# One more tile of dequantisation ahead on the vector queue, in a transformer layer with 4-bit FFN weights

## The chip, the cores and the metric

The kernel runs on the 8 cores of one Trainium2 chip. Each core computes one half (1024 tokens) of one of four sequences, with no exchange between cores; the weights are the same for all. The metric is device time in microseconds of the slowest core.

## What is computed

One post-norm layer on x of shape (4, 2048, 2048), hidden size D = 2048, FFN width 8192:

```python
qkv = einsum('bsh,oh->bso', x, w_qkv) + b_qkv          # one head of width 2048
probs = softmax(q @ k.T / sqrt(2048)); context = probs @ v
x = layernorm(x + context @ w_out.T + b_out)
w_up   = ((w_up_q   - 7.5) * repeat(w_up_scale,   64, axis=1)).T
w_down = ((w_down_q - 7.5) * repeat(w_down_scale, 64, axis=1)).T
x2 = relu(x @ w_up + b_up + x @ up_lora_a @ up_lora_b)           # rank 16
x  = layernorm(x + x2 @ w_down + b_down + x2 @ down_lora_a @ down_lora_b)
```

The quantised weights arrive as int32, the scales as float32 already repeated to the shape of the weights. The kernel loads both with a cast to bf16 in the transfer.

## The kernel before

All arrays are transposed: features on the 128 partitions, tokens along the free dimension. Every engine has its own queue of instructions, written out by hand (helper `E`), and runs it strictly in the order of the program; a wait holds back all that is behind it on that engine. Transfers are issued by helper `DMA` (L167); the weight loads all go through the queue of POOL.

**Attention** (until about 1400 us). K stays in SBUF, Q and V go through DRAM; the loops at L371 (Q and K) and L406 (V) are the projections. Their first matmul of each group of 16 waits for the input x (`dx`), the weight panel (`dwq`), the small constants (`dpre`) and the eviction by ACT that frees the PSUM bank.

**FFN** (from about 1400 to 2875 us). The width 8192 is cut into NG = 8 groups. A group has an up phase and a down phase.

- Up phase: GS = 8 units of 128 columns. Unit u needs one pair of loads, `load_up(u)` (quantised values `s_uq`, then scales `s_us`, each 128x2048 bf16), one dequantisation `deq_up(u)` on DVE (L743, in place), 2 x 16 matmuls of 512 columns (L792) with one LoRA matmul each (L799), and two ReLU evictions on ACT (L804) into `s_x2`. DVE has nothing else to do here. After a group's 8 units come 16 LoRA matmuls (L818).
- Down phase: 16 keys, `key = gi * 16 + dc`, each for 128 output features. A key needs one pair of loads `load_dn` (`s_dq`, then `s_ds`, each 128x1024 bf16), one `deq_dn(key)` on DVE (L764), 2 x 8 matmuls (L839), one set for each half of the tokens and each into a PSUM bank of its own (bank 2, then bank 3), and two additions on DVE (L847) that add the banks into `s_acc`. The matmuls of a half wait for `deq_dn(key)` and for the addition of the key before, which frees the bank.

Up and down weights have NBUF = 3 buffers each. The loads of unit or key n + 3 are issued by POOL when the last matmul of n is done; there are three units of the next group, and three keys of it, loaded ahead across the borders between phases. Before the change the order on DVE in an up phase is `deq_up(u)` for each u, the first of a group standing behind the last addition of the down phase before. In a down phase it is: `deq_dn(key + 1)`, addition of key (half 0), addition of key (half 1), `deq_dn(key + 2)`, and so on. The last key of a phase dequantises the first key of the next down phase.

Of the kernel before, what the change touches and what calls it, by code (L numbers as in the profile page):

```python
# [23 lines left out]
def build_program(cfg, debug_outputs=False):  # L24
# [17 lines left out]
    GS = min(8, FC)  # L42
# [123 lines left out]
    def DMA(eng, sem, dst, src, waits=()):  # L166
        E(eng, lambda e: e.dma_start(dst, src), waits, inc=sem, inc_by=16)  # L167

    with contextlib.ExitStack() as stack:
# [164 lines left out]
            adn[:, :].rearrange("(c p) r -> p c r", p=128))  # L334
        pre_all = dpre.n

        for dc in range(DC):
            DMA("g", dx, s_xbf[:, dc * T:(dc + 1) * T], xT[dc * 128:(dc + 1) * 128, :])
        dx_all = dx.n

        wqv = [b[:, :].rearrange("p (c o) -> p c o", o=PA) for b in wq_bufs]
# [17 lines left out]
        for p in range(NPAN):  # L359
            buf = wq_bufs[p % 2]  # L360
            for oc in range(PA // 128):
                o_g = p * PA + oc * 128
                if o_g < 2 * D:
                    is_q = o_g < D
                    for (t0, tn) in (TBS if is_q else KTB):
                        bank = evi[0] % 2
                        mm_w = [(dx, dx_all), (dwq[p % 2], pan_dg[p]),
                                (dpre, pre_all), (act, psA_free[bank])]
                        for dc in range(DC):
                            E("t", (lambda e, dc=dc, bank=bank, t0=t0, tn=tn, oc=oc, buf=buf:  # L370
                                    e.matmul(pp[bank][:, 0:tn],  # L371
                                             buf[:, dc * PA + oc * 128: dc * PA + oc * 128 + 128],
                                             s_xbf[:, dc * T + t0: dc * T + t0 + tn],
                                             start=(dc == 0), stop=(dc == DC - 1))),
                              waits=mm_w if dc == 0 else [],
                              inc=pe if dc == DC - 1 else None)
                        pe_mm = pe.n
                        if is_q:
                            par = evi[0] % 2
                            qb = qev_bufs[par]  # L380
                            E("a", (lambda e, bank=bank, tn=tn, qb=qb, o_g=o_g:
                                    e.activation(qb[:, 0:tn], pp[bank][:, 0:tn], AF.Identity,
                                                 bias=s_bq[:, o_g // 128: o_g // 128 + 1])),
                              waits=[(pe, pe_mm), (dqs[par], qev_free[par])], inc=act)
                            psA_free[bank] = act.n
                            DMA("s", dqs[par], q_scr[o_g:o_g + 128, t0:t0 + tn],
                                qb[:, 0:tn], waits=[(act, act.n)])
                            qev_free[par] = dqs[par].n
                        else:
                            hk = (o_g - D) // 128  # L390
                            E("a", (lambda e, bank=bank, t0=t0, tn=tn, hk=hk, o_g=o_g:
                                    e.activation(s_K[:, hk * T + t0: hk * T + t0 + tn],
                                                 pp[bank][:, 0:tn], AF.Identity,
                                                 bias=s_bq[:, o_g // 128: o_g // 128 + 1])),
                              waits=[(pe, pe_mm)], inc=act)
                            psA_free[bank] = act.n
                        evi[0] += 1
                else:
                    hv0 = o_g - 2 * D
                    for tc in range(TC):  # L400
                        bank = evi[0] % 2
                        mm_w = [(dx, dx_all), (dwq[p % 2], pan_dg[p]),
                                (act, psA_free[bank])]
                        for dc in range(DC):
                            E("t", (lambda e, dc=dc, bank=bank, tc=tc, oc=oc, buf=buf:
                                    e.matmul(pp[bank][:, 0:128],  # L406
                                             s_xbf[:, dc * T + tc * 128: dc * T + tc * 128 + 128],
                                             buf[:, dc * PA + oc * 128: dc * PA + oc * 128 + 128],
                                             start=(dc == 0), stop=(dc == DC - 1))),
                              waits=mm_w if dc == 0 else [],  # L410
                              inc=pe if dc == DC - 1 else None)
                        pe_mm = pe.n
                        par = evi[0] % 2
                        qb = qev_bufs[par]
                        E("a", (lambda e, bank=bank, qb=qb:
                                e.activation(qb[:, 0:128], pp[bank][:, 0:128], AF.Copy)),  # L416
                          waits=[(pe, pe_mm), (dqs[par], qev_free[par])], inc=act)
                        psA_free[bank] = act.n
                        DMA("s", dqs[par], v_scr[tc * 128:(tc + 1) * 128, hv0:hv0 + 128],
                            qb[:, 0:128], waits=[(act, act.n)])  # L420
                        qev_free[par] = dqs[par].n
                        evi[0] += 1
            pan_pe_done[p] = pe.n
            if p + 2 < NPAN:
                load_panel(p + 2)
# [315 lines left out]
        def deq_up(u):  # L741
            E("v", (lambda e, u=u:
                    e.scalar_tensor_tensor(uq_bufs[u % NBUF][:, :], uq_bufs[u % NBUF][:, :],  # L743
                                           7.5, us_bufs[u % NBUF][:, :],
                                           ALU.subtract, ALU.mult)),
              waits=[(duq[u % NBUF], up_dg[u][0]), (dus[u % NBUF], up_dg[u][1])],
              inc=dve)
            up_dve[u] = dve.n
# [13 lines left out]
        def deq_dn(key):  # L762
            E("v", (lambda e, key=key:
                    e.scalar_tensor_tensor(dq_bufs[key % NBUF][:, :], dq_bufs[key % NBUF][:, :],  # L764
                                           7.5, ds_bufs[key % NBUF][:, :],
                                           ALU.subtract, ALU.mult)),
              waits=[(ddn[key % NBUF], dn_dg[key][0]), (dds[key % NBUF], dn_dg[key][1])],
              inc=dve)
            dn_dve[key] = dve.n
# [14 lines left out]
        for gi in range(NG):  # L784
            for i in range(GS):
                u = gi * GS + i
                deq_up(u)
                for bi, (t0, tn) in enumerate(TBS):
                    bank = (len(TBS) * u + bi) % 2
                    for dc in range(DC):  # L790
                        E("t", (lambda e, dc=dc, u=u, bank=bank, t0=t0, tn=tn:
                                e.matmul(pp[bank][:, 0:tn], uq_v[u % NBUF][:, dc, :],  # L792
                                         s_xlnb[:, dc * TO + t0: dc * TO + t0 + tn],
                                         start=(dc == 0), stop=False)),
                          waits=([(dve, max(up_dve[u], dve_t1)),
                                  (act, bank_free.get(("upb", bank), 0))]
                                 if dc == 0 else []))
                    E("t", (lambda e, u=u, bank=bank, t0=t0, tn=tn:
                            e.matmul(pp[bank][:, 0:tn],  # L799
                                     s_bupl[:, u * 128:(u + 1) * 128],  # L800
                                     s_t1[:, t0:t0 + tn], start=False, stop=True)),
                      waits=[(dlb, dlb_all)] if u == 0 else [], inc=pe)
                    E("a", (lambda e, i=i, u=u, bank=bank, t0=t0, tn=tn:
                            e.activation(s_x2[:, i * TO + t0: i * TO + t0 + tn],  # L804
                                         pp[bank][:, 0:tn], AF.Relu,
                                         bias=s_bu[:, u:u + 1])),
                      waits=[(pe, pe.n)], inc=act)
                    bank_free[("upb", bank)] = act.n
                up_pe_done[u] = pe.n
                if u + NBUF < GS * NG:  # L810
                    load_up(u + NBUF)
# [17 lines left out]
            for dc in range(DC):  # L829
                key = gi * DC + dc  # L830
                if dc == 0 and gi == 0:
                    deq_dn(key)
                if key + 1 < NG * DC and key + 1 > max(dn_dve, default=-1):
                    deq_dn(key + 1)
                for bi, (t0, tn) in enumerate(TBS):
                    bank = 2 + (len(TBS) * dc + bi) % 2
                    for i in range(GS):
# [145 lines left out]
```

How the kernel before makes its waits and increments, by code:

```python
            def f(eng):  # L887
                for fn, waits, incs in ops[key]:
                    for h, v in waits:
                        eng.wait_ge(h, v)
                    if fn is not None:
                        ins = fn(eng)
                        for h, d in incs:
                            ins.then_inc(h, d)
```

## Time and profile before

| | us |
|---|---|
| median of the runs (2955.37 and 3025.53) | 2990.45 |
| the profiled execution | 3012.69 |
| its span, from first to last instruction, core 3 (the slowest) | 3011.1 |
| spans of the eight cores | 2932.1 to 3011.1 |
| granted TensorE clock, mean, core 3 | 0.874 |

The profiled core's span is taken as the kernel's time, with 1.6 us around it. All the rows further down are of core 3. Times in them are from the start of the span. Attention ends at about 1400 us, the FFN at about 2875 us, and the last layer norm fills the rest. A row of the timeline gives the start and duration of an instruction, or of several of one kind merged, and in brackets how long its engine had been idle and what it had waited for. Sixteen matmuls at L839 are one key.

### The profile page before, as it was taken

Reading aid. Unit: us, or ns where it says so; the run is one execution under the profiler, and the core shown is the slowest. Engines: PE = TensorE matmul, PEld = TensorE weight load, DVE = VectorE, ACT = ScalarE, POOL = GpSimd, SP = SyncE. Lnnn points to the kernel's source line nnn. Section 1 sums busy time; section 2 is a strip of 40 time slices with the busy share of each in tenths; the row PEclk is TensorE's granted clock in tenths of the full one; section 3 lists DMA queues with packets and bytes.
Section 4 is the critical chain, followed back from the end, with each engine's and each line's share of the span. In section 5 each row is a group of like instructions: output and inputs, shape, how many; then the busy total and the mean of one; then the engine's idle time right before and its main releaser. Section 6 shows DMA issues by size and latency. Waiting matters only on the chain.

```text
span 3011.1 us, 31813 instructions; the slowest of 8 cores (2932.1 to 3011.1 us)
## 1 busy us (share of the span) xinstructions
PE 2128.3 (71%) x11856; PEld 1018.3 (34%) x11856; DVE 683.3 (23%) x721; ACT 430.2 (14%) x884; POOL 440.6 (15%) x469
## 2 busy tenths in 40 slices
PE   0899997788678764863757687676777767667862
PEld 0344456777333321321323233232323323223310
DVE  0000000000110123014242241322415123142456
ACT  0122111222221241141100001010000100001022
POOL 2000000000000001001232132212323222121200
PEclk9999999999879876975988899788989889889965
DMA  9563223322416315654999999999999999999812
GB/s 128 87 98 42 39 40 53 50 47 43 86 48 127 70 35 152 131 81 41 104 109 90 81 107 94 92 82 92 95 93 106 81 87 93 75 100 81 81 11 112
DMA packets 729858, 246.12 MB, mean 82 GB/s; under 512 B 597520, under 2 KB 716352, under 8 KB 729696
## 3 DMA queue, kind: packets, MB, share of 16 engines
q0 software_dynamic: 627184, 189.54, 65.3%
q1 hardware_dynamic: 102528, 54.55, 6.6%
q8 instruction: 102, 1.67, 0.2%
q14 instruction: 44, 0.36, 0.0%
HBM read 404.10 MB, written 25.17 MB: 143 GB/s over the span
## 4 chain that ended last, share of the span: by engine, by line
PE 43%; DMA 36%; DVE 7%; issue 5%; ACT 3%; another core or an unknown queue 3%; POOL 2%; DVEq 0%; ACTq 0%; SPq 0%; POOLq 0%
DMA s_us<-sexpu 12%; PE pp L371 11%; DMA s_ds<-sexpd 11%; PE pp L792 8%; PE pp L839 8%; DMA v_scr<-s_qev 7%; PE pp L501 4%; PE pp L634 3%; PE pp L406 3%; PE pp L586 3%; DMA s_wo<-woutT 2%; DVE s_uq L743 2%; DMA s_vp<-v_scr 2%; DVE s_acc L847 1%
## 5 line engine op out<-in xcount | busy, mean ns | idle before, releaser
L792 PE MATMUL pp<-s_xlnb,s_uq 128*128 128x512 bf16 x2048 | 519.3, 412 | 217.1 <-DVE s_uq L743 217.0
L839 PE MATMUL pp<-s_x,s_dq 128*128 128x512 bf16 x2048 | 475.0, 390 | 222.2 <-DVE s_acc L847 200.2
L371 PE MATMUL pp<-s_xbf,s_wq 128*128 128x512 bf16 x1536 | 334.0, 381 | 90.1 <-DMA s_wq<-wqkvT 90.1
L792 PEld LDWEIGHTS pp<-s_xlnb,s_uq 128*128 128x128 bf16 x2048 | 210.9, 104 | 512.1 <-issue 314.0
L839 PEld LDWEIGHTS pp<-s_x,s_dq 128*128 128x128 bf16 x2048 | 199.3, 100 | 497.5 <-issue 286.1
L406 PE MATMUL pp<-s_wq,s_xbf 128*128 128x128 bf16 x4096 | 262.2, 226 | 69.5 <-ACT s_qev L416 68.9
L804 ACT ACTIVATE s_x<-pp,s_bu 128x512 bf16<-128x512 f32 x128 | 88.2, 689 | 1322.9 <-PE pp L799 1322.9
L406 PEld LDWEIGHTS pp<-s_wq,s_xbf 128*128 128x128 bf16 x4096 | 246.4, 101 | 85.3 <-issue 78.4
L743 DVE SCALAR_TENSOR_TENSOR s_uq<-s_uq,s_us 128x2048 bf16<-128x2048 bf16 x64 | 145.4, 2289 | 514.3 <-DMA s_us<-sexpu 514.3
L371 PEld LDWEIGHTS pp<-s_xbf,s_wq 128*128 128x128 bf16 x1536 | 150.8, 98 | 272.9 <-issue 93.3
L764 DVE SCALAR_TENSOR_TENSOR s_dq<-s_dq,s_ds 128x1024 bf16<-128x1024 bf16 x128 | 156.6, 1224 | 331.9 <-DMA s_ds<-sexpd 331.8
L523 DVE TENSOR_REDUCE s_negm<-s_scores 128x1 f32<-128x2048 f32 x8 | 18.3, 2284 | 889.7 <-ACT s_scores L508 784.6
L847 DVE TENSOR_TENSOR s_acc<-pp,s_acc 128x512 f32<-128x512 f32 x256 | 169.4, 685 | 167.9 <-PE pp L839 167.6
L167 POOL DMA_DIRECT2D s_dq<-wdnqT x128 | 112.1, 876 | 521.3 <-PE pp L839 521.3
L167 POOL DMA_DIRECT2D s_uq<-wupqT x64 | 73.2, 1144 | 569.3 <-PE pp L799 569.3
L634 PE MATMUL pp<-s_ctx,s_wo 128*128 128x512 bf16 x512 | 124.1, 408 | 37.5 <-DMA s_wo<-woutT 35.5
L586 PE MATMUL pp<-s_probsT,s_vp 128*128 128x512 bf16 x512 | 120.9, 400 | 39.5 <-DMA s_vp<-v_scr 38.9
L501 PE MATMUL pp<-s_K,s_q 128*128 128x512 bf16 x512 | 120.6, 400 | 21.6 <-DMA s_q<-q_scr 21.6
L167 POOL DMA_DIRECT2D s_wq<-wqkvT x24 | 27.6, 1150 | 635.3 <-PE pp L371 354.6
L167 POOL DMA_DIRECT2D s_ds<-sexpd x128 | 113.2, 884 | 0.0
L416 ACT ACTIVATE s_qev<-pp 128x128 bf16<-128x128 f32 x256 | 69.6, 278 | 261.6 <-DMA v_scr<-s_qev 223.6
L634 PEld LDWEIGHTS pp<-s_ctx,s_wo 128*128 128x128 bf16 x512 | 52.4, 104 | 109.2 <-issue 57.8
(83 smaller groups left out, 990.1 us busy)
## 6 DMA issues: line engine op xcount, KB each, us to landing
s_uq<-wupqT POOLq DMA_DIRECT2D x64, 512.0 KB, 16.8
s_us<-sexpu POOLq DMA_DIRECT2D x64, 512.0 KB, 21.9
s_dq<-wdnqT POOLq DMA_DIRECT2D x128, 256.0 KB, 5.8
s_ds<-sexpd POOLq DMA_DIRECT2D x128, 256.0 KB, 6.4
s_wq<-wqkvT POOLq DMA_DIRECT2D x24, 1024.0 KB, 9.8
s_wo<-woutT POOLq DMA_DIRECT2D x16, 1024.0 KB, 12.0
s_vp<-v_scr SPq DMA_DIRECT2D x16, 1024.0 KB, 7.4
s_xbf<-xT POOLq DMA_DIRECT2D x16, 512.0 KB, 36.6
```

The costliest lines, as they stand in the source:

```text
L167: E(eng, lambda e: e.dma_start(dst, src), waits, inc=sem, inc_by=16)
L371: e.matmul(pp[bank][:, 0:tn], buf[:, dc * PA + oc * 128: dc * PA + oc * 128 + 128], s_xbf[:, dc * T + t0: dc * T + t0 + tn], start=(dc == ...
L406: e.matmul(pp[bank][:, 0:128], s_xbf[:, dc * T + tc * 128: dc * T + tc * 128 + 128], buf[:, dc * PA + oc * 128: dc * PA + oc * 128 + 128], ...
L501: e.matmul(pp[skb][:, 0:kn], q_bufs[qpar][:, hc * QW: hc * QW + 128], s_K[:, hc * T + k0: hc * T + k0 + kn], start=(hc == 0), stop=(hc == ...
L586: e.matmul(pp[bank][:, 0:QBS], vp_v[vpar][:, tc, hh * 128: hh * 128 + 128], probsT_v[:, tc, :], start=(tc == 0), stop=(tc == TC - 1))),
L634: e.matmul(pp[bank][:, 0:QBS], wo_v[wpar][:, hc, oh * 128: oh * 128 + 128], s_ctx[:, hc * QBS:(hc + 1) * QBS], start=(hc == 0), stop=(hc = ...
L743: e.scalar_tensor_tensor(uq_bufs[u % NBUF][:, :], uq_bufs[u % NBUF][:, :], 7.5, us_bufs[u % NBUF][:, :], ALU.subtract, ALU.mult)),
L764: e.scalar_tensor_tensor(dq_bufs[key % NBUF][:, :], dq_bufs[key % NBUF][:, :], 7.5, ds_bufs[key % NBUF][:, :], ALU.subtract, ALU.mult)),
L792: e.matmul(pp[bank][:, 0:tn], uq_v[u % NBUF][:, dc, :], s_xlnb[:, dc * TO + t0: dc * TO + t0 + tn], start=(dc == 0), stop=False)),
L804: e.activation(s_x2[:, i * TO + t0: i * TO + t0 + tn], pp[bank][:, 0:tn], AF.Relu, bias=s_bu[:, u:u + 1])),
L839: e.matmul(pp[bank][:, 0:tn], dq_v[key % NBUF][:, i, :], s_x2[:, i * TO + t0: i * TO + t0 + tn], start=(i == 0), stop=(i == GS - 1))),
L847: e.tensor_add(s_acc[:, dc * TO + t0: dc * TO + t0 + tn], pp[bank][:, 0:tn], s_acc[:, dc * TO + t0: dc * TO + t0 + tn])),
```

## The change

In the projections the wait for `dx` is moved from the front of the list of waits to its end, on the same instruction; `dx_at` is recorded and not used. In the up phase the dequantisation of the units u + 1 and u + 2 is put on DVE's queue ahead of unit u's matmuls, and this goes on across the end of the group, so that the first two units of the next group are dequantised ahead of the down phase's work on DVE. In the down phase `deq_dn(key + 2)` instead of `deq_dn(key + 1)` is put ahead of the two additions of key. The number of buffers, the loads and the conditions on which POOL issues them stay as they are.

```diff
+        dx_at = {}
         for dc in range(DC):
             DMA("g", dx, s_xbf[:, dc * T:(dc + 1) * T], xT[dc * 128:(dc + 1) * 128, :])
+            dx_at[dc] = dx.n
...
-                        mm_w = [(dx, dx_all), (dwq[p % 2], pan_dg[p]),
+                        mm_w = [(dwq[p % 2], pan_dg[p]),
                                 (dpre, pre_all), (act, psA_free[bank])]
...
-                              waits=mm_w if dc == 0 else [],
+                              waits=(mm_w + [(dx, dx_all)]) if dc == 0 else [],
...
                 u = gi * GS + i
-                deq_up(u)
+                if u == 0:
+                    deq_up(u)
+                for u2 in (u + 1, u + 2):
+                    if u2 < GS * NG and u2 <= u + NBUF - 1 and                        u2 > max(up_dve, default=-1):
+                        deq_up(u2)
...
                 if dc == 0 and gi == 0:
                     deq_dn(key)
-                if key + 1 < NG * DC and key + 1 > max(dn_dve, default=-1):
-                    deq_dn(key + 1)
+                for k2 in (key + 1, key + 2):
+                    if k2 < NG * DC and k2 <= key + NBUF - 1 and                        k2 > max(dn_dve, default=-1):
+                        deq_dn(k2)
```

The same edit of the waits is made at L406.

## Rows read from the trace of the kernel before

**Rows 1.** The page: engines' busy time, and the DMA share in 40 slices.

```profile
PE 2128.3 (71%) x11856; PEld 1018.3 (34%) x11856; DVE 683.3 (23%) x721; ACT 430.2 (14%) x884; POOL 440.6 (15%) x469
...
DMA  9563223322416315654999999999999999999812
```

**Rows 2.** The page: the chain that ended last, by engine and by line.

```profile
PE 43%; DMA 36%; DVE 7%; issue 5%; ACT 3%; another core or an unknown queue 3%; POOL 2%; DVEq 0%; ACTq 0%; SPq 0%; POOLq 0%
DMA s_us<-sexpu 12%; PE pp L371 11%; DMA s_ds<-sexpd 11%; PE pp L792 8%; PE pp L839 8%; DMA v_scr<-s_qev 7%; PE pp L501 4%; PE pp L634 3%; PE pp L406 3%; PE pp L586 3%; DMA s_wo<-woutT 2%; DVE s_uq L743 2%; DMA s_vp<-v_scr 2%; DVE s_acc L847 1%
```

**Rows 3.** The page, groups of instructions: busy, mean ns | idle before, releaser.

```profile
L792 PE MATMUL pp<-s_xlnb,s_uq 128*128 128x512 bf16 x2048 | 519.3, 412 | 217.1 <-DVE s_uq L743 217.0
L839 PE MATMUL pp<-s_x,s_dq 128*128 128x512 bf16 x2048 | 475.0, 390 | 222.2 <-DVE s_acc L847 200.2
...
L764 DVE SCALAR_TENSOR_TENSOR s_dq<-s_dq,s_ds 128x1024 bf16<-128x1024 bf16 x128 | 156.6, 1224 | 331.9 <-DMA s_ds<-sexpd 331.8
...
L847 DVE TENSOR_TENSOR s_acc<-pp,s_acc 128x512 f32<-128x512 f32 x256 | 169.4, 685 | 167.9 <-PE pp L839 167.6
```

**Rows 4.** Windows of one up and one down phase, all engines, clock, DMA share.

```profile
1602.00:1692.00 90.00, 71.29 (x286) 29.59 (x287) 17.50 (x9) 11.03 (x16) 18.25 (x16) 0.90 1.02 83
1692.00:1784.00 92.00, 59.10 (x261) 24.62 (x259) 40.59 (x49) 0.00 (x0) 27.95 (x32) 0.89 1.13 102
```

**Rows 5.** Timeline in the second down phase, from a key to three keys later.

```profile
1742.43 3.61 PE L839 MATMUL pp<-s_x,s_dq 128*128 128x512 bf16 x16 [1.59 <-DVE s_acc L847]
...
1746.60 0.88 POOL L167 DMA_DIRECT2D s_dq<-wdnqT  x1 [3.45 <-PE pp L839]
1746.72 7.22 PE L839 MATMUL pp<-s_x,s_dq 128*128 128x512 bf16 x32 [0.68 <-DVE s_acc L847]
...
1752.76 1.22 DVE L764 SCALAR_TENSOR_TENSOR s_dq<-s_dq,s_ds 128x1024 bf16<-128x1024 bf16 x1 [1.55 <-DMA s_ds<-sexpd]
1753.90 1.28 DVE L847 TENSOR_TENSOR s_acc<-pp,s_acc 128x512 f32<-128x512 f32 x2
...
1754.73 1.46 PE L839 MATMUL pp<-s_x,s_dq 128*128 128x512 bf16 x6 [0.79 <-DVE s_acc L847]
```

**Rows 6.** Timeline: start, stall and end of the second down phase.

```profile
1677.14 1.14 POOL L167 DMA_DIRECT2D s_uq<-wupqT  x1 [7.85 <-PE pp L799]
...
1692.59 10.53 PE L839 MATMUL pp<-s_x,s_dq 128*128 128x512 bf16 x48
...
1696.78 0.87 POOL L167 DMA_DIRECT2D s_dq<-wdnqT  x1 [5.93 <-PE pp L839]
...
1721.81 1.23 DVE L764 SCALAR_TENSOR_TENSOR s_dq<-s_dq,s_ds 128x1024 bf16<-128x1024 bf16 x1 [21.27 <-DMA s_ds<-sexpd]
...
1723.78 11.84 PE L839 MATMUL pp<-s_x,s_dq 128*128 128x512 bf16 x48 [20.66 <-DVE s_acc L847]
...
1783.99 5.30 PE L792 MATMUL pp<-s_xlnb,s_uq 128*128 128x512 bf16 x16 [3.32 <-DVE s_uq L743]
```

**Rows 7.** Timeline: end of the first down phase, start of the next up phase.

```profile
1584.06 0.88 POOL L167 DMA_DIRECT2D s_dq<-wdnqT  x1 [3.85 <-PE pp L839]
...
1585.72 12.21 PE L839 MATMUL pp<-s_x,s_dq 128*128 128x512 bf16 x48 [2.21 <-DVE s_acc L847]
...
1591.57 0.87 POOL L167 DMA_DIRECT2D s_dq<-wdnqT  x1 [5.76 <-PE pp L839]
...
1597.88 1.23 DVE L764 SCALAR_TENSOR_TENSOR s_dq<-s_dq,s_ds 128x1024 bf16<-128x1024 bf16 x1 [2.54 <-DMA s_ds<-sexpd]
...
1600.22 6.68 DVE L743 SCALAR_TENSOR_TENSOR s_uq<-s_uq,s_us 128x2048 bf16<-128x2048 bf16 x3
1602.79 5.69 PE L792 MATMUL pp<-s_xlnb,s_uq 128*128 128x512 bf16 x16 [4.86 <-DVE s_uq L743]
...
1612.91 1.14 POOL L167 DMA_DIRECT2D s_uq<-wupqT  x1 [12.67 <-PE pp L799]
```

**Rows 8.** Instructions by tile: transfer times of the down scales, then of the up scales.

```profile
DMA to landing us min/median/max: 4.9/6.4/27.8
...
DMA to landing us min/median/max: 9.2/21.9/41.1
```

**Rows 9.** Waits in the V projection: total, times, longest.

```profile
PE pp L406 <- ACT s_qev L416: 68.9, 49, 4.6
```

More of the change, by code:

```diff
@@ L401, in build_program @@
                         bank = evi[0] % 2
-                        mm_w = [(dx, dx_all), (dwq[p % 2], pan_dg[p]),
+                        mm_w = [(dwq[p % 2], pan_dg[p]),
                                 (act, psA_free[bank])]
@@ L409, in build_program @@
                                              start=(dc == 0), stop=(dc == DC - 1))),
-                              waits=mm_w if dc == 0 else [],
+                              waits=(mm_w + [(dx, dx_all)]) if dc == 0 else [],
                               inc=pe if dc == DC - 1 else None)
```

## The prediction, made blind

> **What bounds the kernel now.** I read the engines' shares first. No engine is full: PE is busy 71%, DVE 23%, while the 16 DMA engines stand at nine tenths or more in nearly every slice of the FFN [rows 1]. The chain that ended last agrees: 43% PE, 36% DMA, and of the DMA 12% is the loads of the up scales and 11% those of the down scales [rows 2]. So the FFN is the place. The groups of instructions say by which hand the transfers hold PE up: in the up phase PE waits 217 us for the dequantisation, in the down phase 200 us for the addition L847. The addition itself is short (0.685 us); DVE idles 332 us ahead of `deq_dn`, for the scales' transfer [rows 3]. The addition is late because it stands behind a `deq_dn` that waits for a transfer. That is the order which the change alters.
>
> The timeline of the down phase gives the loop exactly [rows 5]. A key starts at 1742.43; its 16 matmuls end and POOL issues the loads for three keys later at 1746.60 (4.17 us after the start); these are in and DVE starts the dequantisation at 1752.76 (L = 6.16 us after the issue); dequantisation, addition and handover take 1.97 us, and PE starts at 1754.73. The sum, 4.17 + 6.16 + 1.97 = 12.30 us, is the distance of three keys, since there are three buffers: 4.1 us a key, against 3.6 us of matmuls. Over the phase from the restart at 1723.78 to its end at 1780.7 (1783.99 less the idle 3.32) there are 13 keys in 56.9 us, 4.38 us a key [rows 6], so L is 7.0 us on average (3 x 4.38 - 6.14). The phase is bound by a round trip, shared by three keys.
>
> **The change, part by part.**
>
> *Down phase, the round trip.* Put `deq_dn(key + 2)` ahead of the additions of key. The matmuls of key + 1 need the addition of key (it frees their bank). They now wait for the weights of key + 2, not only for their own. The loads for key + 2 are issued when key - 1 is done. So the same chain, end of a key, issue, L, dequantisation, addition, start, now spans two keys: key - 1 to key + 1. The third buffer no longer helps, because it is held, dequantised, while PE waits. Queued behind the waiting DVE instruction are the two additions; PE waits for these, and POOL for PE. The period becomes (6.14 + L)/2.
>
> Which L? With fewer transfers in flight a pair should land sooner than the mean 7.0. The nearest row: the pair issued at 1591.57, 7.5 us after the pair before it (1584.06), so with little queued ahead, was in use at 1597.88, L = 6.3 [rows 7]. The lowest bound is the quickest scales' transfer, 4.9 us, plus 0.88 us for POOL's issue of the first of the pair: 5.8 us [rows 8, 5]. I take 6.3: 12.4 us for two keys, 6.2 a key.
>
> A middle down phase worked through, from its start (1692.59 = 0) [rows 6]. Before: three keys that are loaded, then a stall until key 3's pair, queued behind the up loads, lands at 29.2; key 3 starts at 31.2 and the phase ends at 88.1. After: key 1 starts late, since its bank waits for an addition behind `deq_up` of the second next unit, whose load was issued only at 1677.14. With 1.14 us to the scales' issue and their median of 21.9 us [rows 8] it is there at 7.6, and key 1 starts at about 12. This costs nothing, being covered by the same stall. (Uncovered it would be some 8 us.) Key 2 now waits for key 3's pair and starts at 31.1 where key 3 did. After an idle of that length it takes 5.3 us and ends at 36.4; key 3 follows to 40.0. Key 4 waits for key 5's pair, issued at 36.9: 36.9 + 6.3 + 2.0 = 45.2. From there 12.4 us for two keys: key 14 starts at 107.2, key 15 at 111.5, end 115. That is 27 us more than 88. The first phase and the last, which have no such stall, lose 14 or 13 keys x 1.8 us = 25. Eight phases: 6 x 27 + 2 x 25 = 212 us.
>
> *Clock.* The idle of 5.2 us in two keys won't be evenly split: by the walk it is 4.5 and 0.7 us. After 1.59 us idle a key takes 3.61 us [rows 5]; after 20.66 us three keys take 11.84 instead of 10.53; after 3.32 and 4.86 us sixteen matmuls take 5.30 and 5.69 [rows 6, 7]. So each longer pause can cost 1.3 to 2.1 us of a clock at its lower level, in the chain, five times a phase: up to 8 x 5 x 1.7 = 68 us. The gap is near the edge of what the rows show, and I take half: +34. The Trainium skill, "TensorE: Matmul & The Clock Gate" (Part 1 and the part on thin-M loops), has just this pattern, compute shorter than the wait for the next tile, throttled at each tile; by it the whole 68 would be paid.
>
> *Border from down to up.* Before: PE ends at 1597.9, and DVE still has an addition pair and the dequantisation of the next unit in front of PE's start at 1602.79: 4.86 us, 3.32 at the next border [rows 7, 6], and the first sixteen matmuls run slow (5.3 to 5.7 instead of 3.6). With these units dequantised earlier, PE goes on at once. The next load is issued only after that unit (1612.91), and the last down pair had long landed, so the gain passes on: 7 borders x (3.7 + 1.8) = -38 us. Within the up phase nothing changes: DVE has no other work there and dequantises on landing already.
>
> *Relief.* Each core asks for less per microsecond in the down phase. L could fall to 5.8: -20 us. Up pairs, in a phase of 90 us with the DMA share at 1.02 [rows 4], could come 5% sooner: -31. Bounds 0 and -60, taken: -30.
>
> *Projections.* The same waits, one moved last. On the 49 occasions that PE waits for ACT there [rows 9], one more met wait is tested after the last to come. The whole handover from addition to matmul is 0.14 us (1753.90 + 0.69 to 1754.73) [rows 5], so at most 7 us; taken: 0. The work at these lines is otherwise untouched.
>
> *Sum:* 212 + 34 - 38 - 30 = +178 us. On the profiled 3012.7 this is 3191; that execution lies 22 us above the median 2990, so 3168 for the comparison.
>
> **The rivals.**
>
> *A. The down phase doesn't slow down, because transfers only look slow for being queued.* The window shows the DMA share at 1.13, full [rows 4]. If throughput and not the round trip sets the pace, one pair in flight could land much sooner. The point that decides: some 104 keys run on the new loop, so a gain of 38 us at the borders is used up at 4.38 + 0.37 = 4.75 us a key, that is at L = 3.4. Below it the change is no loss; at L = 2.6 it would be the bare 38 us gain, 2952. Against: the quickest transfer of 128 took 4.9 by itself [rows 8], and the loop's arithmetic closes to the hundredth [rows 5]. The Trainium skill, "DMA: Bandwidth & Descriptors" (Anatomy of one DMA), prices a transfer at 2.0 us plus bytes over 436 GB/s, 2.6 us for 256 KB; as an estimate L would be 3.5 and the case would be this one. The trace's 4.9 to 6.4 us disagree with that price here. Chance 0.07.
>
> *B. The clock falls in full and nothing is relieved.* 212 + 68 - 38 = +242: 3232. The whole down phase would run in bursts of two keys every 14.1 us. For it: 3.32 us of idle was enough. Chance 0.2.
>
> *C. Relief in full and a clock that holds:* 212 - 38 - 60 = +114: 3104. Eight cores drift against each other, and any that leaves room speeds up others. Chance 0.2.
>
> *D. The early `deq_up` is not covered:* in phases where the up pair lands late, key 1 and 2 slip and the next loads too, 8 us x 6 = 48 more. The stall of 20 us stands against it [rows 6]. Chance 0.05, within B's reach.
>
> **How the numbers follow.** My forecast, both effects in part, has 0.48: 3168, its own range 3125 to 3210. With B and C the range that leaves out about 2 in 10 is 3075 to 3255. A change within 2% (60 us, about what a measurement of this kernel can tell from none) needs an L near 4 us: 0.06. Faster by over 2% needs a gain beyond all the borders give: 0.02. Slower: 0.92.
>
> **What would show it.** In the profile after: the idle of PE ahead of L839, for L847, up from 200 to about 350 to 450 us; down phases of 110 to 120 us in place of 88, up phases of 85 to 90; between two issues of down pairs 12 to 14 us for every two; PE without a gap at the border from down to up, and L743 no longer right before it; the pair's landing at about 6 us; the DMA share in the down phase well under 1.13. Wrong would be: key-to-key 4.4 us (A), or PE ahead of L839 waiting for something other than the addition.

## The result, and the profile after

| | us |
|---|---|
| before, median (10 runs, 2955.37 to 3107.73) | 3019.59 |
| after, median (11 runs, 3197.01 to 3328.16) | 3237.53 |
| after / before | 1.078, 95% interval 1.068 to 1.087 |
| spans of the eight cores in the profiled execution after | 3149.4 to 3195.9 |
| predicted | 3168, range 3075 to 3255 |

The change makes the kernel 7.8% slower. The direction and the mechanism were as forecast, and the time is inside the range; the forecast was 5.9% (3168 over 2990), below the measured interval. In some executions of either kernel one half of the chip runs at a lower clock and takes longer, whatever the kernel does; such runs are left out of every ratio (here and in the table of experiments, where a kernel with too few others has medians alone), and where the sums of phases are averaged below, it is over cores 4 to 7, on which neither profiled execution shows this.

The page of the kernel after, slowest core (core 2): shares, DMA share and granted clock in 40 slices, groups (busy, mean ns | idle before, releaser), then three of the issues with their median time to landing. L846 is what was L839, L854 the addition (L847 before), L766 `deq_dn` (L764), L798 the up matmuls (L792), L745 `deq_up`.

```profile
PE 2201.9 (69%) x11856; PEld 1037.7 (32%) x11856; DVE 687.2 (22%) x721; ACT 428.7 (13%) x884; POOL 440.5 (14%) x469
...
PEclk9999999998798779767888888887888878889875
DMA  9553323323164157379699799897997979988712
...
L846 PE MATMUL pp<-s_x,s_dq 128*128 128x512 bf16 x2048 | 570.3, 446 | 409.9 <-DVE s_acc L854 379.1
L798 PE MATMUL pp<-s_xlnb,s_uq 128*128 128x512 bf16 x2048 | 505.4, 404 | 145.8 <-DVE s_uq L745 143.8
...
L766 DVE SCALAR_TENSOR_TENSOR s_dq<-s_dq,s_ds 128x1024 bf16<-128x1024 bf16 x128 | 156.7, 1225 | 473.8 <-DMA s_ds<-sexpd 473.8
...
s_us<-sexpu POOLq DMA_DIRECT2D x64, 512.0 KB, 20.7
s_dq<-wdnqT POOLq DMA_DIRECT2D x128, 256.0 KB, 4.7
s_ds<-sexpd POOLq DMA_DIRECT2D x128, 256.0 KB, 5.3
```

The wait of the down matmuls for the addition went from 200 to 379 us [rows 3], and the matmuls themselves from a mean of 390 to 446 ns: the same 2048 instructions, slower. The DMA engines, at nine tenths through the whole FFN before [rows 1], now have slices of six and seven. The up matmuls wait less, 144 us for 217. DVE's work is unchanged, 1.225 us a dequantisation.

The timeline of a down phase after (core 2; start, duration, and idle before), first its start, then the steady part, then its end:

```profile
1717.40 3.63 PE L846 MATMUL pp<-s_x,s_dq 128*128 128x512 bf16 x16
...
1735.36 2.29 DVE L745 SCALAR_TENSOR_TENSOR s_uq<-s_uq,s_us 128x2048 bf16<-128x2048 bf16 x1 [15.50 <-DMA s_us<-sexpu]
...
1739.54 5.17 PE L846 MATMUL pp<-s_x,s_dq 128*128 128x512 bf16 x16 [18.52 <-DVE s_acc L854]
1746.66 3.61 PE L846 MATMUL pp<-s_x,s_dq 128*128 128x512 bf16 x16 [1.95 <-DVE s_acc L854]
...
1767.50 9.99 PE L846 MATMUL pp<-s_x,s_dq 128*128 128x512 bf16 x32 [5.05 <-DVE s_acc L854]
...
1774.60 0.87 POOL L167 DMA_DIRECT2D s_dq<-wdnqT  x1 [9.84 <-PE pp L846]
...
1780.72 1.23 DVE L766 SCALAR_TENSOR_TENSOR s_dq<-s_dq,s_ds 128x1024 bf16<-128x1024 bf16 x1 [5.82 <-DMA s_ds<-sexpd]
1781.87 1.28 DVE L854 TENSOR_TENSOR s_acc<-pp,s_acc 128x512 f32<-128x512 f32 x2
...
1782.70 9.23 PE L846 MATMUL pp<-s_x,s_dq 128*128 128x512 bf16 x32 [5.20 <-DVE s_acc L854]
1796.97 8.75 PE L846 MATMUL pp<-s_x,s_dq 128*128 128x512 bf16 x32 [5.05 <-DVE s_acc L854]
...
1838.82 5.03 PE L846 MATMUL pp<-s_x,s_dq 128*128 128x512 bf16 x16 [5.38 <-DVE s_acc L854]
1843.69 3.62 PE L798 MATMUL pp<-s_xlnb,s_uq 128*128 128x512 bf16 x16
```

PE works in bursts of two keys (x32), one every 14 us (14.3 from 1782.70 to 1796.97, 41.85 for the three up to 1838.82), with some 5.1 us of idle between; before it ran three keys in 12.3 us [rows 5]. Each burst is released by an addition that stands behind `deq_dn`, which stands behind a transfer: 6.12 us from issue (1774.60) to use (1780.72), nearly the same as before (6.16). The two keys of the bursts shown take 8.75 to 9.99 us, and 7.2 at the higher clock: each burst begins at the lower one, as two windows of one burst say (0.50 of full clock in the first 4.30 us, 1.00 after):

```profile
1782.70:1787.00 4.30, 4.30 (x11) 1.55 (x12) 2.23 (x3) 0.00 (x0) 0.00 (x0) 0.50 0.29 28
1787.30:1791.90 4.60, 4.60 (x22) 1.89 (x20) 0.69 (x1) 0.00 (x0) 1.75 (x2) 1.00 0.23 22
```

At the end PE passes from the last key to the next up phase without idle; before there were 3.3 and 4.9 us [rows 6, 7].

The stretch 1767 to 1838 of this phase as one window (like the two above: length, busy time of PE, PEld, DVE, ACT and POOL, then clock, DMA share, GB/s):

```profile
1767.00:1838.00 71.00, 45.41 (x160) 17.71 (x160) 24.83 (x31) 0.00 (x0) 17.48 (x20) 0.83 0.76 74
```

The DMA share is 0.76; over the whole phase (1717 to 1844) it is 0.80, against 1.13 before [rows 4]. The DMA engines have less to do in each burst, though everything waits for transfers. The granted clock is a mix of the two levels, 1.2 and 2.4 GHz, at 0.83.

### The profile page after: what moved, and what is told of

It reads as the page before. It is cut to its first block, busy times and chain, and to the rows that moved or that the text cites. A ratio compares the mean times of both kernels' runs of the same rounds, so it can differ in the third digit from the quotient of the medians.

```text
span 3195.9 us, 31813 instructions; the slowest of 8 cores (3149.4 to 3195.9 us)
## 1 busy us (share of the span) xinstructions
PE 2201.9 (69%) x11856; PEld 1037.7 (32%) x11856; DVE 687.2 (22%) x721; ACT 428.7 (13%) x884; POOL 440.5 (14%) x469
## 4 chain that ended last, share of the span: by engine, by line
PE 43%; DMA 35%; DVE 6%; issue 6%; ACT 3%; another core or an unknown queue 3%; POOL 2%; DVEq 0%; ACTq 0%; SPq 0%; POOLq 0%
DMA s_us<-sexpu 12%; DMA s_ds<-sexpd 11%; PE pp L846 11%; PE pp L373 10%; PE pp L798 8%; DMA v_scr<-s_qev 7%; PE pp L503 4%; PE pp L588 3%; PE pp L636 3%; DMA s_wo<-woutT 2%; PE pp L408 2%; POOL s_dq L167 2%; DVE s_acc L854 1%; DMA s_vp<-v_scr 1%
## 5 line engine op out<-in xcount | busy, mean ns | idle before, releaser
L846 PE MATMUL pp<-s_x,s_dq 128*128 128x512 bf16 x2048 | 570.3, 446 | 409.9 <-DVE s_acc L854 379.1
L798 PE MATMUL pp<-s_xlnb,s_uq 128*128 128x512 bf16 x2048 | 505.4, 404 | 145.8 <-DVE s_uq L745 143.8
L846 PEld LDWEIGHTS pp<-s_x,s_dq 128*128 128x128 bf16 x2048 | 221.1, 111 | 758.7 <-issue 603.0
L798 PEld LDWEIGHTS pp<-s_xlnb,s_uq 128*128 128x128 bf16 x2048 | 207.8, 103 | 428.2 <-issue 219.2
L408 PE MATMUL pp<-s_wq,s_xbf 128*128 128x128 bf16 x4096 | 262.6, 227 | 69.8 <-ACT s_qev L418 69.3
L745 DVE SCALAR_TENSOR_TENSOR s_uq<-s_uq,s_us 128x2048 bf16<-128x2048 bf16 x64 | 146.6, 2291 | 608.6 <-DMA s_us<-sexpu 608.6
L408 PEld LDWEIGHTS pp<-s_wq,s_xbf 128*128 128x128 bf16 x4096 | 248.5, 102 | 84.0 <-issue 78.0
L766 DVE SCALAR_TENSOR_TENSOR s_dq<-s_dq,s_ds 128x1024 bf16<-128x1024 bf16 x128 | 156.7, 1225 | 473.8 <-DMA s_ds<-sexpd 473.8
L854 DVE TENSOR_TENSOR s_acc<-pp,s_acc 128x512 f32<-128x512 f32 x256 | 169.2, 685 | 122.6 <-PE pp L846 122.5
## 6 DMA issues: line engine op xcount, KB each, us to landing
s_wo<-woutT POOLq DMA_DIRECT2D x16, 1024.0 KB, 12.3
```

Of the source, the lines that this page charges most:

```text
L408: e.matmul(pp[bank][:, 0:128], s_xbf[:, dc * T + tc * 128: dc * T + tc * 128 + 128], buf[:, dc * PA + oc * 128: dc * PA + oc * 128 + 128], ...
L798: e.matmul(pp[bank][:, 0:tn], uq_v[u % NBUF][:, dc, :], s_xlnb[:, dc * TO + t0: dc * TO + t0 + tn], start=(dc == 0), stop=False)),
L846: e.matmul(pp[bank][:, 0:tn], dq_v[key % NBUF][:, i, :], s_x2[:, i * TO + t0: i * TO + t0 + tn], start=(i == 0), stop=(i == GS - 1))),
L854: e.tensor_add(s_acc[:, dc * TO + t0: dc * TO + t0 + tn], pp[bank][:, 0:tn], s_acc[:, dc * TO + t0: dc * TO + t0 + tn])),
```

## The experiments

Each kernel was run beside the kernel before. The ratios are to it, with a 95% interval; the medians are those of the kernel and of the kernel before, over all their runs. To see where time sits I added up, from the timeline of PE, for the eight groups of the FFN: up phases (first to last up matmul of a group), down phases (first to last down matmul), and the gaps from a down phase to the next up phase. Columns: core 0 / core 5 of the profiled execution; single cores differ by tens of us from each other in the same kernel, so only large differences, or those seen on all cores, are read.

| kernel | time against before | up phases | down phases | gaps |
|---|---|---|---|---|
| before | | 679 / 643 | 642 / 688 | 26 / 31 |
| after | 1.078 (1.068 to 1.087) | 575 / 585 | 949 / 949 | none |
| down edit alone | 1.102 (1.065 to 1.139) | 673 / 610 | 937 / 931 | 60 / 57 |
| up edit alone | 0.974 (0.959 to 0.989) | 643 / 627 | 608 / 651 | none |
| order of waits alone | 1.010 (0.991 to 1.029) | 654 / 638 | 639 / 658 | 28 / 25 |
| after, extra matmuls | 1.055 (1.020 to 1.089) | 639 / 646 | 809 / 816 | none |
| after, 4 down buffers | 0.973 (0.961 to 0.984) | 614 / 580 | 643 / 651 | none |
| the same, 3 keys ahead | 1.089 (1.076 to 1.103) | 591 / 659 | 923 / 877 | none |
| after, dequantised behind the additions | 0.986 (0.975 to 0.997) | 637 / 648 | 651 / 612 | none |
| up edit, one unit ahead | 2998 to 3022 (medians) | 624 / 656 | 686 / 709 | none |
| before, 4 down buffers | 2990 to 3047 (medians) | 650 / 681 | 603 / 622 | 25 / 27 |
| up edit, between additions | 2946 to 3047 (medians) | 655 / 645 | 630 / 577 | none |
| up edit, between, 4 buffers | 0.954 (0.944 to 0.964) | 690 / 623 | 566 / 576 | none |
| up edit, 4 down buffers | 0.955 (0.945 to 0.966) | 651 / 648 | 547 / 544 | none |

### The parts alone

```diff
-                if key + 1 < NG * DC and key + 1 > max(dn_dve, default=-1):
-                    deq_dn(key + 1)
+                for k2 in (key + 1, key + 2):
+                    if k2 < NG * DC and k2 <= key + NBUF - 1 and k2 > max(dn_dve, default=-1):
+                        deq_dn(k2)
```

> Only the down edit (deq_dn of key + 2 ahead of the two additions of key). Theory (the round trip of issue, transfer, dequantisation, addition and matmuls is shared by two keys instead of three): down phases of 110 to 125 us instead of 70 to 95, all of the loss is here, 260 to 280 us more than before in the FFN, so 8.5 to 9.5% slower than before, and slower than the full change by the border gain of 26 to 40 us. Rival (the loss is made by the early up dequantisation, which holds DVE at the start of each down phase for an up transfer): within 2% of before.

Measured: 1.102, above the 8.5 to 9.5% expected, which the interval still holds. The down phases are as long as with the whole change (931 to 937 us against 949), so the whole loss is made by this edit, and not by the up edit. What I had not seen is that the gaps at the border double. Its timeline on core 0 at such a border:

```profile
1656.71 1.23 DVE L764 SCALAR_TENSOR_TENSOR s_dq<-s_dq,s_ds 128x1024 bf16<-128x1024 bf16 x1 [5.92 <-DMA s_ds<-sexpd]
...
1659.05 6.69 DVE L743 SCALAR_TENSOR_TENSOR s_uq<-s_uq,s_us 128x2048 bf16<-128x2048 bf16 x3
1661.59 5.22 PE L792 MATMUL pp<-s_xlnb,s_uq 128*128 128x512 bf16 x16 [8.21 <-DVE s_uq L743]
```

The last key's additions, and behind them `deq_up`, now wait for a pair of the next down phase that is needed only 80 us later. PE idles 8.2 us. The up edit, in the full change, removes this too.

```diff
-                deq_up(u)
+                if u == 0:
+                    deq_up(u)
+                for u2 in (u + 1, u + 2):
+                    if u2 < GS * NG and u2 <= u + NBUF - 1 and u2 > max(up_dve, default=-1):
+                        deq_up(u2)
```

> Only the up edit (the first two units of the next group dequantised ahead of the down phase's work on DVE). Theory: PE goes from the last key to the next up phase without a gap (3.3 to 4.9 us before, seven times) and with the clock up (5.3 us for sixteen matmuls becomes 3.6): 0.5 to 1.5% faster. Key 1 starts 15 to 20 us late in each down phase, but behind a stall of 20 us that was there already, so down phases stay at 70 to 95 us. Rival (this delay is not covered): each of six down phases 8 us longer or more, and the kernel no faster or 1 to 2% slower.

Measured: 0.974, a gain larger than the 0.5 to 1.5% that I expected, though the interval (1.1 to 4.1%) reaches into that. The gaps are gone, and the down phases are not longer in sum (608 and 651 us for 642 and 688): the late key 1 is covered. Core 0, the end of a down phase and the start of another:

```profile
1689.71 3.63 PE L843 MATMUL pp<-s_x,s_dq 128*128 128x512 bf16 x16
1694.79 7.07 PE L843 MATMUL pp<-s_x,s_dq 128*128 128x512 bf16 x32 [1.45 <-DVE s_acc L851]
...
1770.16 6.01 PE L843 MATMUL pp<-s_x,s_dq 128*128 128x512 bf16 x16 [7.74 <-DVE s_acc L851]
1776.00 3.62 PE L796 MATMUL pp<-s_xlnb,s_uq 128*128 128x512 bf16 x16
```

The first up matmuls take 3.62 us, not 5.3 to 5.7 [rows 6, 7]. Up and down phases are also both shorter than in the profiled execution of before, but so are they, in part, with only the order of waits changed, so executions differ by that much. The traces show one more gain, at the start of the down phases. In the six middle phases of all eight cores the longest wait of PE ahead of key 4 is 17.0 us in the mean before and 8.0 here; it is 14 us or more in 34 of the 48 phases before and in 2 here; and key 4 starts 28.1 us after the phase's start for 33.1. That is 5 us in each of six phases. The late key 1 does not merely hide behind the old stall: the stall ahead of key 3 gets shorter. Why key 3's pair is there sooner is not shown.

```diff
-                        mm_w = [(dx, dx_all), (dwq[p % 2], pan_dg[p]),
+                        mm_w = [(dwq[p % 2], pan_dg[p]),
...
-                              waits=mm_w if dc == 0 else [],
+                              waits=(mm_w + [(dx, dx_all)]) if dc == 0 else [],
```

> Only the wait for the input x moved to the end of the list in the projections. Theory: no difference that can be measured, the projections (0 to 784 us) within 7 us of before. Rival: a test more after each wait for ACT, 352 groups, makes up to 20 us there (0.7% slower).

Measured: 1.010, with an interval from 0.991 to 1.029, so no difference that can be told in the kernel's time. The traces can tell it: the V projection, from the first matmul of its loop to the last (L406, L408 with the edit), takes 335.0 to 337.8 us in the six kernels that have this edit (means of eight cores) and 327.2 to 332.1 us in the eight that don't. The edit costs about 7 us there, the bound that the prediction gave. The loop at L371 takes 334 to 336 us with and without it, and 349 in this one run, for which there is no explanation.

### The clock

```diff
                 dn_pe_done[key] = pe.n
+                if 2 <= dc < DC - 1:
+                    for fi in range(10):
+                        E("t", lambda e: e.matmul(pp[0][:, 0:512], s_id[:, :],
+                                                  s_t1[:, 0:512], start=True, stop=True))
```

> The changed kernel with ten further matmuls of 512 columns (2.15 us at the higher clock level) behind each of keys 2 to 14, into a PSUM bank that is free in the down phase; their product is not used. PE's idle of 5.0 us in two keys becomes 0.7 to 1 us, and the transfers are still what it waits for. Theory (the pauses of 5 us pull the clock down, and the slow matmuls behind them lie in the round trip): every key at 3.6 us, two keys in 12.3 instead of 14.0 us, down phases some 8 us shorter, 1.5 to 2.5% faster than the changed kernel although PE does more, clock in the down phase at 0.95 or more instead of 0.85. Rival (the clock isn't in the chain, the slow matmuls run in time that would be idle): the down phases stay as they are or grow by up to 2 us per pair of keys, no faster than the changed kernel or slower.

Measured: 1.055 against 1.078. The two intervals overlap (1.055 rests on two runs of each kernel), but the spans of cores 4 to 7 don't: their median is 3084.9 us (3070.1 to 3090.3), against 3167.4 (3149.4 to 3189.0) for the kernel after. That is 82 us less for 1040 matmuls more. The timeline of PE on core 0 (L862 are the added ones), and the stretch 1740 to 1815 as a window:

```profile
1760.99 3.62 PE L846 MATMUL pp<-s_x,s_dq 128*128 128x512 bf16 x16 [0.89 <-DVE s_acc L854]
1764.44 2.32 PE L862 MATMUL pp<-s_t,s_id 128*128 128x512 bf16 x10
1766.98 3.61 PE L846 MATMUL pp<-s_x,s_dq 128*128 128x512 bf16 x16 [0.22 <-DVE s_acc L854]
1770.44 2.32 PE L862 MATMUL pp<-s_t,s_id 128*128 128x512 bf16 x10
1773.06 3.61 PE L846 MATMUL pp<-s_x,s_dq 128*128 128x512 bf16 x16 [0.30 <-DVE s_acc L854]
```

```profile
1740.00:1815.00 75.00, 68.78 (x314) 29.66 (x312) 27.36 (x34) 0.00 (x0) 20.86 (x25) 1.00 0.90 85
```

In this stretch the clock is at its higher level all through (1.00 for 0.83), each key takes 3.6 us, and two keys take 12.1 us (1760.99 to 1773.06), the 12.3 to 12.4 that the walk through the round trip gives, instead of 14. It holds on every core: from key 6 to key 14, over all phases and eight cores, a key takes 4.56 us before, 7.05 after and 6.30 with the extra matmuls, and the granted clock there is 0.84 after and 0.99 with them. So the slow matmuls do lie in the round trip. On the mean of cores 4 to 7 up and down phases together went from 1544 to 1465 us, 79 less, of which 68 lie in the down phases: the full term of the prediction, not half. How the gain is split between the phases differs from core to core. On cores 0 and 5 the down phases fell by 140 and 133 us and the up phases rose by 64 and 61; on cores 4 and 6 the down phases fell by 7 and 35 us and the up phases by 57 and 37. I can't say what decides this, and read only the sum and the time per key.

### How many keys share the round trip

```diff
-        dq_bufs, ds_bufs = (s_dq0, s_dq1, s_dq2), (s_ds0, s_ds1, s_ds2)
+        dq_bufs, ds_bufs = (s_dq0, s_dq1, s_dq2, s_dq3), (s_ds0, s_ds1, s_ds2, s_ds3)
...
+        NBD = 4        # buffers of the down weights, in place of NBUF in load_dn, deq_dn and the matmuls
```

> The changed kernel with a fourth buffer for the down weights, dequantisation still two keys ahead. A key's loads are issued when the key four before it is done, so the round trip of 12.3 us is shared by three keys again. Theory: 4.1 to 4.4 us a key, down phases back at 70 to 95 us, PE's idle ahead of the down matmuls back to 200 us, the kernel at or up to 1.5% below the time of before (the border gain). Rival (the loss is in the dequantisation standing before the additions, whatever the number of buffers): down phases stay at 110 to 125 us.

Measured: 0.973, more gain than the 1.5% at most that was expected. Down phases back at 643 and 651 us. The order on DVE is that of the changed kernel, so the order is not bad in itself; it uses up one buffer, and a fourth gives it back.

The same with one key more ahead:

```diff
-                for k2 in (key + 1, key + 2):
-                    if k2 < NG * DC and k2 <= key + NBUF - 1 and k2 > max(dn_dve, default=-1):
+                for k2 in (key + 1, key + 2, key + 3):
+                    if k2 < NG * DC and k2 <= key + NBD - 1 and k2 > max(dn_dve, default=-1):
```

> Four buffers for the down weights and the dequantisation three keys ahead, in front of the additions. Theory: the number of keys that share the round trip is buffers less keys ahead plus one, here two as in the changed kernel: bursts of two keys every 14 us, down phases of 105 to 130 us, 7 to 9% slower than before in spite of the fourth buffer. Rival (a fourth buffer is enough): as with four buffers and two ahead, 2 to 3% faster than before.

Measured: 1.089. The bursts of two are back, here on core 3:

```profile
1784.30 9.12 PE L849 MATMUL pp<-s_x,s_dq 128*128 128x512 bf16 x32 [4.94 <-DVE s_acc L857]
1798.39 5.30 PE L849 MATMUL pp<-s_x,s_dq 128*128 128x512 bf16 x16 [4.97 <-DVE s_acc L857]
1804.00 3.61 PE L849 MATMUL pp<-s_x,s_dq 128*128 128x512 bf16 x16 [0.31 <-DVE s_acc L857]
1812.20 8.75 PE L849 MATMUL pp<-s_x,s_dq 128*128 128x512 bf16 x32 [4.58 <-DVE s_acc L857]
```

They come every 14 us, with four buffers. The rule that fits these kernels: the keys that share a round trip are the buffers, less the keys of lookahead that stand in front of the additions, plus one. 3 - 1 + 1 = 3 before, 3 - 2 + 1 = 2 after, 4 - 2 + 1 = 3 and 4 - 3 + 1 = 2 here.

The third test leaves three buffers and two keys of lookahead and moves only the place:

```diff
                 if dc == 0 and gi == 0:
                     deq_dn(key)
-                for k2 in (key + 1, key + 2):
-                    if k2 < NG * DC and k2 <= key + NBUF - 1 and k2 > max(dn_dve, default=-1):
-                        deq_dn(k2)
+                    deq_dn(key + 1)
...
                 dn_pe_done[key] = pe.n
+                for k2 in (key + 1, key + 2):
+                    if k2 < NG * DC and k2 <= key + NBUF - 1 and k2 > max(dn_dve, default=-1):
+                        deq_dn(k2)
```

> The changed kernel, dequantisation still two keys ahead and three buffers, but deq_dn(key + 2) stands behind the two additions of key instead of ahead of them. Theory (the loss is made by the place: an addition that frees a bank stands behind a wait for a later transfer): key + 1 needs only its own weights, dequantised a key ago, the round trip is shared by three keys again, 4.1 to 4.4 us a key, down phases of 70 to 90 us, 2 to 4% faster than before, like the up edit alone. Rival (looking two keys ahead with three buffers is what costs, wherever it stands): down phases of 110 to 125 us.

Measured: 0.986, less gain than the 2 to 4% expected (the cause isn't known; the interval overlaps that of the up edit alone), but the loss is gone: down phases of 651 and 612 us. These groups of L846 and its likes, from the pages of the kernels with the dequantisation behind the additions, with four buffers, and with four buffers and three keys ahead, tell the same:

```profile
L844 PE MATMUL pp<-s_x,s_dq 128*128 128x512 bf16 x2007 | 495.4, 405 | 202.2 <-DVE s_acc L852 180.4
```

```profile
L849 PE MATMUL pp<-s_x,s_dq 128*128 128x512 bf16 x2007 | 487.5, 400 | 212.6 <-DVE s_acc L857 182.3
```

```profile
L849 PE MATMUL pp<-s_x,s_dq 128*128 128x512 bf16 x2048 | 571.0, 447 | 410.0 <-DVE s_acc L857 382.7
```

180 to 182 us of waiting for the addition where three keys share the trip, 383 where two do, as in the kernel before (200) and after (379). The loss is not in dequantising two keys ahead, but in what stands behind its wait.

### Beyond both kernels

> The kernel before with a fourth buffer for the down weights. If the round trip alone bounds the down phase, four keys share it: 12.3 / 4 = 3.1, less than the 3.6 us of matmuls, so 3.6 us a key, phases 8 to 10 us shorter and the kernel 2 to 2.5% faster. If the transfers' own throughput is close (a pair about every 4.2 to 4.4 us), the key stays at 4.2 to 4.4 us, transfers take longer to land (7 to 9 instead of 6.4 us) and the kernel gains under 1%.

The fourth buffer as above, order as before the change. Measured: medians 2990 and 3047. Its page has this for the down scales:

```profile
s_ds<-sexpd POOLq DMA_DIRECT2D x128, 256.0 KB, 9.1
```

With four in flight a transfer takes 9.1 us to land, for 6.4 with three [rows 8]. The down phases are shorter by 39 and 66 us, and from key 6 to key 14 a key takes 4.05 us (eight cores) for 4.56, not 3.6: the second of the two expected outcomes for the transfers, and more gain than it allowed. Part of what the fourth buffer gives is taken back by the longer time to land.

```diff
-                if key + 1 < NG * DC and key + 1 > max(dn_dve, default=-1):
-                    deq_dn(key + 1)
...
                     bank_free[("dn", bank)] = dve.n
+                    if bi == 0 and key + 1 < NG * DC:
+                        deq_dn(key + 1)
```

> The up edit alone, and in the down phase the dequantisation of key + 1 between the two additions of key, three buffers. A late transfer is then followed by the dequantisation and the matmuls at once, without the addition between them: the round trip is 12.3 - 0.8 = 11.5 us for three keys, 3.85 us a key. Expected 0.5 to 1% faster than the up edit alone, 1.5 to 2.5% faster than before. Rival (transfers' throughput bounds the key at 4.2 to 4.4 us): as the up edit alone.

This stands beside the up edit. Measured: medians 2946 and 3047. On cores 4 to 7 of the profiled execution the spans are 2827.2 to 2848.8 us; for the up edit alone they were 2868.2 to 2884.3. That would be a gain of about 1%, but from one execution of each, so it is a hint and no more.

> The same with a fourth buffer for the down weights. If the round trip bounds the phase: 3.6 to 3.7 us a key, 3 to 4% faster than before. If the transfers' throughput bounds it: no better than with three buffers, 1 to 2% faster than before.

Measured: 0.954, a larger gain than either case expected (3 to 4%, and 1 to 2% where transfers bind).

> The up edit alone with a fourth buffer for the down weights, order of the down phase as before. Expected between the up edit alone (2.6% faster than before) and the same with the dequantisation between the additions (4.6%): 3.5 to 4.5% faster than before; PE waits less for additions than the 150 us of the up edit alone, and the down transfers take 7 to 8 instead of 6.4 us to land.

Measured: 0.955, in the range expected, though the down scales take 9.4 us to land and not 7 to 8; the lowest median of all, 2854.38 us. With a fourth buffer the place between the additions adds nothing that can be seen (0.954 and 0.955, other runs of before). Down matmuls of the up edit with four buffers:

```profile
L846 PE MATMUL pp<-s_x,s_dq 128*128 128x512 bf16 x2048 | 472.2, 391 | 140.0 <-DVE s_acc L854 107.7
```

108 us of waiting, for 200 before; down phases of 547 and 544 us, 4.3 us a key with the stall at the start included. Of the versions tried this is, with the one just above, the fastest: the up half of the change, and 4 KB of SBUF per partition for a fourth pair of down buffers.

```diff
-                for u2 in (u + 1, u + 2):
+                for u2 in (u + 1,):
```

> The up edit with one unit ahead instead of two, so that only one unit of the next group is dequantised ahead of the down phase's work. The gap of PE at the border closes just as well. Theory (with two ahead key 1 waits for an up transfer, behind a stall that is there anyway): the same time as the up edit with two, within 1%, key 1 starting 3.6 us after key 0. Rival (this wait does cost, or does good, in the kernel with the up edit): more than 1% apart from the up edit with two units ahead.

Measured: medians 2998 and 3022. By the time alone it can't be told from two units ahead, but the down phases are longer (686 and 709 us against 608 and 651), with the gaps closed in both. The traces show where: the stall ahead of key 3 is back. The longest wait ahead of key 4 has a mean of 15.4 us and is 14 us or more in 31 of 48 middle phases, as before the change (17.0 us, 34 of 48), and not as with two units ahead (8.0 us, 2 of 48). The kernel after (both edits) has 8 of 48 such phases, the down edit alone 36. So it is the second unit, the one that makes key 1 late, that shortens the stall: the rival in its second form, where this wait does good.

## Why the prediction was right, point by point

- **What bounds the kernel.** A round trip in the down phase, shared by as many keys as buffers allow: shown by the four kernels of the rule above. That DVE's addition was the hand and not the cause is shown by the dequantisation put behind it.
- **Down phase, the round trip: 212 us.** On cores 4 to 7 the down phases sum to 666 us before and 924 after (means of four), +258; with the clock held up by the extra matmuls they sum to 856, +190. So the walk was 22 us too large. L was taken as 6.3 us; it is 6.12 in the rows above and 5.3 + 0.88 = 6.2 by the medians, and the burst of two every 12.4 us was measured at 12.1 with the clock held up. The walk's error is at the start of a phase: it has key 4 of a middle phase some 10 us later than before (45.2 against 34.8), where the traces have 5 (36.6 against 31.9).
- **Clock: 34 of 68. This is the term that was mis-sized**: it measured 68 us in the down phases, and 79 with the up phases. A burst of two begins, every time, after some 5 us of idle, and pays. I had called this near the edge of the rows, while 3.32 us of idle had been enough for 5.30 in place of 3.61 [rows 6], so the rows gave no ground for half. That the full term comes out at just 68 is partly chance: five pauses a phase were counted, where the walk itself has six, and cores 4 to 7 show 53 to 61 idle times of 3.5 to 15 us in eight phases, some seven a phase. The Trainium skill, "TensorE: Matmul & The Clock Gate" (Part 1, on thin-M loops), describes a loop whose compute is shorter than the wait for the next tile and which is throttled at every tile. The trace agrees that each burst is throttled, 8.75 to 9.99 us for two keys in place of 7.2. But 7.2 us of matmuls stand here against some 5 us of waiting, so it was not "just this pattern".
- **Border: -38 us.** The gaps fell by 29 us (26.5, 30.8, 30.5 and 28.4 before, none after), and the up phases start with 3.62 us in place of 5.3 to 5.7. Right. That the down edit would double the gaps if left alone (60 and 57 us) was missed; it doesn't show in the whole. The shorter stall at the start of the down phases, which the up edit brings with it, was missed too.
- **Relief: -30 us.** The up phases went from a mean of 642.8 to 620.3 us, -22.5, of which the clock at the border is 7 x 1.8 = 13. That leaves some 10 for relief: it was taken too large.
- **The sum.** On cores 4 to 7: 258 - 22 - 30 = +206 us in the FFN, where the same terms made +178. The walk that was too large hid part of the clock that was too small; border and relief together made 52 and not 68. The measured ratio times the median of 2990 is 3223 us. That lies inside the stated range, but outside the forecast's own part of it (3125 to 3210), and 9 us from rival B (3232). The median of the spans of cores 4 to 7 rose by 215 us (2952.7 to 3167.4); some 10 of it are from before the FFN.
- **Projections: 0.** About 7 us, at the bound that was given: the V projection has a mean of 328.4 us before and 335.1 after.
- **The late key 1** came at 1739.54, 22 us after the phase's start and not 12, since the up pair took longer to land than the median. Key 2 started 29.3 us after the start, the walk had 31.1. So it was covered, as said. **Rival D** did not occur in the sum either: the middle phases of cores 4 to 7 have a mean of 118.3 us, and the walk with the clock in full gives 123 or more.
- **Rival A** (transfers quick once alone) is refuted by the 6.12 us. That the loop's arithmetic closes to the hundredth was no evidence against it, since its terms are differences between times of the same rows. The price per transfer of the Trainium skill, "DMA: Bandwidth & Descriptors" (Anatomy of one DMA), 2.6 us, is not met by these loads in any run here: the least medians are 4.7 us for the values and 5.3 for the scales, and the quickest single one took 4.2. **Rival B** (full clock, no relief) had the better half: the full clock was right, and of the relief a third came.

## What to carry to other kernels

Count for every prefetch what the instructions *behind* its wait give free. On an in-order queue a step put earlier is a step that may block everything after it; if that is the step that frees a bank or a buffer, each tile of lookahead takes one buffer out of the rotation (buffers - lookahead + 1 tiles share the round trip). And where the new idle times are longer than those at which the trace shows the clock down, charge the clock in full.

## What I had not expected

- Work that is useless made the kernel faster: 1040 matmuls more, at most ten behind a key, and 82 us less, by holding the granted clock at 0.99 in place of 0.84 in the steady part of the down phase.
- The median time to land of the same transfer goes with the number of keys that share the round trip, and not with the number of buffers: 5.3 and 5.4 us for two keys (three buffers, and four with three keys ahead), 6.4 and 6.6 us for three keys (three buffers, and four with two keys ahead), 9.1 and 9.4 us for four.
- One more dequantisation ahead of the down phase, which makes key 1 late, shortens the stall that follows.
- The two edits are not independent: the gap at the border is 26 us in all before, 60 with the down edit alone, and none with both.
